# Transposing DMAs for the tokens of a graph attention, and a new order in the middle phase

## The edit

First phase: ScalarE now makes the high part of the normalised tokens (z_high) and GpSimd the low part (z_low), both in SBUF; eight transposing DMAs a step put them into zT_high and zT_low, which have two buffers. Normalisation runs three steps ahead of the attention instead of two, the input has three buffers, the loops begin a step earlier. TensorE's transposes, their PSUM buffer and the two evacuations are gone; the result of probabilities times values (pv_ps) has two buffers. Middle phase: VectorE normalises the probabilities directly behind the row maximum, ahead of a key chunk's low part; on TensorE the rows' attention part comes last in the step. The buffer indices (s.i % 3, o3[t % 2]) are left out below where nothing else changes.

```diff
@@ -142,8 +142,10 @@
         rstd = a.sb("rstd", [P, TILES], F32)
         nmean = a.sb("minus_mean", [P, TILES], F32)
         nmr = a.sb("minus_mean_rstd", [P, TILES], F32)
-        zh = a.sb("zT_high", [P, KC, TOK], F16)
-        zl = a.sb("zT_low", [P, KC, TOK], F16)
+        znh = a.sb("z_high", [P, TILES, D], F16)
+        znl = a.sb("z_low", [P, TILES, D], F16)
+        zh = a.sb("zT_high", [P, 2, KC, TOK], F16)
+        zl = a.sb("zT_low", [P, 2, KC, TOK], F16)
         qh = a.sb("q_high", [P, 2, KC, TOK], F16)
         ql = a.sb("q_low", [P, 2, KC, TOK], F16)
@@ -164,14 +166,13 @@
         on = a.sb("out_norm", [P, 2, D], F32)
         x1b = a.sb("x1_out", [P, 2, TILES, D], F32)
-        zT_ps = a.ps("zT_ps", [P, TOK])
         pr_ps = [a.ps(f"proj_ps{n}", [P, TOK]) for n in range(2)]
         s_ps = a.ps("score_ps", [P, 2 * 512])
         p_ps = a.ps("pT_ps", [P, 2 * 512])
-        o_ps = a.ps("pv_ps", [P, 512])
+        o_ps = [a.ps(f"pv_ps{n}", [P, 512]) for n in range(2)]
         s3 = s_ps[:, 512 - KC * P:512 + KC * P].rearrange("p (j c) -> p j c", j=NJ)
         p3 = p_ps[:, 0:NJ * P].rearrange("p (j c) -> p j c", j=NJ)
-        o3 = o_ps[:, 0:HEADS * VW].rearrange("p (h c) -> p h c", h=HEADS)
+        o3 = [o[:, 0:HEADS * VW].rearrange("p (h c) -> p h c", h=HEADS) for o in o_ps]
         sem = a.sem
...
@@ -194,9 +195,10 @@
         pv_done, rs_done, o_done, x1_done = sem("pv_done"), sem("rs_done"), sem("o_done"), sem("x1_done")
         x1_out = [sem("x1_out0"), sem("x1_out1")]
         NP = 2 * KC + TILES
-
-
-        FIRST, LAST = -1, STEPS
+        ZT = 16 * 2 * TILES
+
+
+        FIRST, LAST = -2, STEPS
         block = ctx.enter_context(nc.Block())
@@ -213,17 +215,22 @@
             for n in range(2):
                 sp.dma_start(adjb[n * NODES:(n + 1) * NODES, :].rearrange("q (g k) -> q g k", g=GPS),
                              adj_v[0]).then_inc(adj_in, 16)
-            sp.dma_start(xin[:, 1], x_v[1]).then_inc(x_in[1], 16)
+            for n in (1, 2):
+                sp.dma_start(xin[:, n], x_v[n]).then_inc(x_in[n], 16)
+
+            def turn(s):
+
+                reach(sp, proj_done, NP * (s.i - 1))
+                for t in range(TILES):
+                    c = slice(P * t, P * t + P)
+                    sp.wait_ge(zl_done, TILES * s.i + t + 1)
+                    sp.dma_start_transpose(out=zh[:, s.par, :, c], in_=znh[:, t, :]).then_inc(zT_in, 16)
+                    sp.dma_start_transpose(out=zl[:, s.par, :, c], in_=znl[:, t, :]).then_inc(zT_in, 16)
             def body(s):
-                ahead, prev = s.plus(2), s.plus(-1)
-                if 0 <= s.b and ahead.b < STEPS:
-
-                    sp.wait_ge(z_done, TILES * (s.i + 1))
-                    sp.wait_ge(xres_done, s.i + 1)
-                    sp.dma_start(xin[:, s.par], x_v[ahead.i]).then_inc(x_in[s.par], 16)
-                if ahead.b < STEPS:
+                ahead, prev, ah, far = s.plus(2), s.plus(-1), s.plus(3), s.plus(4)
+                if s.b >= -1 and ahead.b < STEPS:
                     reach(sp, mask_done, s.i + 2)
                     for n in range(2):
@@ -232,7 +239,15 @@
                 if prev.b >= 0:
                     sp.wait_ge(x1_done, TILES * (prev.i + 1))
                     sp.dma_start(x1_v[prev.i], x1b[:, prev.par]).then_inc(x1_out[prev.par], 16)
-
+                if s.b >= -1 and far.b < STEPS:
+
+                    sp.wait_ge(z_done, TILES * (s.i + 2))
+                    sp.wait_ge(xres_done, s.i + 2)
+                    sp.dma_start(xin[:, far.i % 3], x_v[far.i]).then_inc(x_in[far.i % 3], 16)
+                if ah.b < STEPS:
+                    turn(ah)
+
+            turn(Step(0, 0))
             all_steps(body, FIRST, LAST)
             for n in range(2):
                 sp.wait_ge(x1_out[n], 16 * (STEPS // 2))
@@ -278,6 +293,13 @@
                 g.tensor_tensor(sv, sv, mx[:, t % 2, :].unsqueeze(2).to_broadcast([P, HEADS, NODES]),
                                 ALU.subtract).then_inc(sub_done, 1)
+            def z_low(s, t):
+
+                pool.wait_ge(zh_done, TILES * s.i + t + 1)
+                if t == 0:
+                    reach(pool, zT_in, ZT * s.i)
+                g.tensor_tensor(znl[:, t, :], z[:, t, :], znh[:, t, :], ALU.subtract).then_inc(zl_done, 1)
+
             def residual(s, t):
                 pool.wait_ge(o_done, TILES * s.i + t + 1)
...
@@ -309,19 +331,28 @@
                     subtract(s, 1)
                 if tail:
                     residual(prev, 3)
+                if ah.b < STEPS:
+                    ln(ah)
                 if nx.b >= 1 and nx.b < STEPS:
                     add_bv(nx)
                 if main:
                     subtract(s, 2)
                 if ah.b < STEPS:
-                    ln(ah)
+                    z_low(ah, 0)
+                    z_low(ah, 1)
                 if main:
                     subtract(s, 3)
+                if ah.b < STEPS:
+                    z_low(ah, 2)
+                    z_low(ah, 3)
+                if main:
                     residual(s, 0)
                     residual(s, 1)
             pool.wait_ge(const_set, 2)
             ln(Step(0, 0))
+            for t in range(TILES):
+                z_low(Step(0, 0), t)
             pool.wait_ge(tops_done, NW + 1)
             g.partition_all_reduce(topa[:].rearrange("p a n -> p (a n)"), tops[:].rearrange("p a n -> p (a n)"),
                                    P, RMAX).then_inc(topall_done, 1)
@@ -336,13 +367,15 @@
                 if t == 0:
                     act.wait_ge(rstd_done, s.i + 1)
-                    reach(act, zT_done, KC * s.i)
-                s_.activation(z[:, t, :], xin[:, s.par, t, :], ACT.Identity, bias=nmr[:, t:t + 1],
+                    reach(act, zl_done, TILES * s.i)
+                s_.activation(z[:, t, :], xin[:, s.i % 3, t, :], ACT.Identity, bias=nmr[:, t:t + 1],
                               scale=rstd[:, t:t + 1]).then_inc(z_done, 1)
-            def zT_high(s, k):
-                act.wait_ge(zT_done, KC * s.i + k + 1)
-                s_.copy(zh[:, k, :], zT_ps[:]).then_inc(zTh_done, 1)
+            def z_high(s, t):
+                act.wait_ge(z_done, TILES * s.i + t + 1)
+                if t == 0:
+                    reach(act, zT_in, ZT * s.i)
+                s_.copy(znh[:, t, :], z[:, t, :]).then_inc(zh_done, 1)
             def proj_high(s, n):
                 act.wait_ge(proj_done, NP * s.i + n + 1)
@@ -365,16 +398,10 @@
                 s_.copy(pth[:, t % 2], p3).then_inc(pTh_done, 1)
             def body(s):
-                prev, nx, ah = s.plus(-1), s.plus(1), s.plus(2)
-                main, proj, norm, tail = 0 <= s.b < STEPS, nx.b < STEPS, ah.b < STEPS, prev.b >= 0
-                turn = 0 < nx.b < STEPS
-                if turn:
-                    zT_high(nx, 0)
-                    zT_high(nx, 1)
+                prev, nx, ah = s.plus(-1), s.plus(1), s.plus(3)
+                main, proj, norm, tail = 0 <= s.b < STEPS, 0 <= nx.b < STEPS, ah.b < STEPS, prev.b >= 0
                 if tail:
                     pT_high(prev, 3)
-                if turn:
-                    zT_high(nx, 2)
                 if main:
                     exp(s, 0)
                 if proj:
@@ -394,6 +421,8 @@
                     normalise(ah, 0)
                     normalise(ah, 1)
                     normalise(ah, 2)
+                    z_high(ah, 0)
+                    z_high(ah, 1)
                 if proj:
                     proj_high(nx, 5)
                 if main:
@@ -402,6 +431,8 @@
                     proj_high(nx, 6)
                 if norm:
                     normalise(ah, 3)
+                    z_high(ah, 2)
+                    z_high(ah, 3)
                 if proj:
                     proj_high(nx, 7)
                 if main:
@@ -417,10 +448,9 @@
             first = Step(0, 0)
             for t in range(TILES):
                 normalise(first, t)
-            zT_high(first, 0)
+            for t in range(TILES):
+                z_high(first, t)
             for n in range(NW):
-                if n + 1 < KC:
-                    zT_high(first, n + 1)
                 act.wait_ge(scales_done, 1)
                 s_.activation(wh[:, n].rearrange("p k n -> p (k n)"), wst[:, n].rearrange("p k n -> p (k n)"),
                               ACT.Copy, scale=cscale[:, n:n + 1]).then_inc(wh_done, 1)
@@ -433,9 +463,9 @@
             v = nc.vector
             def stats(s):
-                dve.wait_ge(x_in[s.par], 16 * (s.turn + 1))
+                dve.wait_ge(x_in[s.i % 3], 16 * (s.i // 3 + 1))
                 for t in range(TILES):
-                    last = v.bn_stats(stat[:, t, :], xin[:, s.par, t, :])
+                    last = v.bn_stats(stat[:, t, :], xin[:, s.i % 3, t, :])
                 last.then_inc(bn_done, 1)
                 dve.wait_ge(bn_done, s.i + 1)
...
@@ -484,25 +510,19 @@
             def divide(s, t):
```

(73 more changed lines are left out.)

## The computation

```
x = x + gnn(layernorm(x), adj)           # softmax(q k^T / sqrt(32) + beta*adj, masked) v
hs = layernorm(x); n = ln(hs)*g1 + b1
scores = sigmoid(n @ Wr + br); picked = the 10 lowest per graph
merged = where(picked, attention(n) @ Wo + bo, (n + scores*pooled) @ Wm + bm)
h = hs + merged
x = x + h + gelu(ln(h) @ W1 + bf1) @ W2 + bf2
```

## The kernel as it stood

| what | value |
| --- | --- |
| time, median of 3 runs | 1929.24 us (1927.69 to 1934.13) |
| profiled execution: its own time / its span | 1933.25 us / 1931.5 us |
| TensorE, VectorE, ScalarE, GpSimd busy, share of the span | 92%, 63%, 37%, 21% |
| first phase, 105 to 490 us (385.00 us): TensorE, VectorE, ScalarE, GpSimd busy | 372.97, 296.14, 197.26, 239.00 us |
| middle phase, 560 to 980 us (420.00 us): the same | 366.12, 301.69, 175.87, 46.68 us |
| first phase, GpSimd: 128x384 addition L288, mean; subtraction of the row maximum L278, mean | 997 ns; 1472 ns |
| middle phase, transposing DMA (128x384 float16), from issue to landing, median | 2.4 us |

### Profiler output for the unedited kernel

The page is one execution under the profiler, slowest core; times in us unless marked ns, Lnnn a source line. Parts: engine busy times, 40 slices in busy tenths (PEclk is TensorE's granted clock), DMA queues, the critical chain, the costliest instruction groups (busy, mean ns, idle before and its releaser), DMA issues. The chain is left out here.

```text
span 1931.5 us, 50202 instructions
## 1 busy us (share of the span) xinstructions
PE 1776.9 (92%) x21550; PEld 1073.1 (56%) x21550; DVE 1223.5 (63%) x2547; ACT 723.1 (37%) x1210; POOL 408.3 (21%) x473
## 2 busy tenths in 40 slices
PE   5999999999945999999999958999999999999999
PEld 2666666666632566666666635555555555555554
DVE  5777777777747677777777637555555555555554
ACT  3454545455413434444444314222222222222221
POOL 3566666565530110101010000000000000000000
PEclk9999999999957999999999977999999999999999
DMA  3112121211042222223222042222222222222210
GB/s 106 57 44 76 46 74 46 74 46 58 35 136 56 49 85 65 85 67 84 67 83 55 30 150 70 69 68 68 68 69 67 72 81 74 65 65 65 66 33 33
DMA packets 195303, 130.84 MB, mean 68 GB/s; under 512 B 132131, under 2 KB 194598, under 8 KB 195110
## 3 DMA queue, kind: packets, MB, share of 16 engines
q1 hardware_dynamic: 195110, 128.00, 23.1%
HBM read 65.04 MB, written 37.75 MB: 53 GB/s over the span
## 5 line engine op out<-in xcount | busy, mean ns | idle before, releaser
L898 ACT ACTIVATE mlp_act<-mlp_u_ps,mlp_u_bias,mlp_u_scale 128x512 f32<-128x512 f32 x192 | 149.2, 777 | 500.8 <-PE mlp_u_ps L1075 500.8
L977 DVE TENSOR_SCALAR mlp_act_high<-mlp_act,mlp_act_scale 128x512 f16<-128x512 f32 x192 | 93.3, 486 | 337.4 <-ACT mlp_act L898 297.1
L1092 PE MATMUL mlp_y_ps<-mlp_w_high,mlp_act_high 128*128 128x384 f16 x768 | 250.4, 326 | 0.7 <-DVE mlp_w_low L969 0.7
L1093 PE MATMUL mlp_y_ps<-mlp_w_low,mlp_act_high 128*128 128x384 f16 x768 | 250.4, 326 | 0.0
L1094 PE MATMUL mlp_y_ps<-mlp_w_high,mlp_act_low 128*128 128x384 f16 x768 | 250.4, 326 | 0.0
L1073 PE MATMUL mlp_u_ps<-mlp_zT_high,mlp_w_high 128*128 128x512 f16 x576 | 219.6, 381 | 5.6 <-DVE mlp_w_low L1050 5.6
L1074 PE MATMUL mlp_u_ps<-mlp_zT_low,mlp_w_high 128*128 128x512 f16 x576 | 219.5, 381 | 0.0
L1075 PE MATMUL mlp_u_ps<-mlp_zT_high,mlp_w_low 128*128 128x512 f16 x576 | 219.3, 381 | 0.0
L979 DVE SCALAR_TENSOR_TENSOR mlp_act_low<-mlp_act,mlp_act_scale,mlp_act_high 128x512 f16<-128x512 f32 x192 | 144.2, 751 | 6.9
L851 POOL TENSOR_SCALAR mlp_minus_mean<-mlp_mean_var 128x4 f32<-128x4 f32 x16 | 3.7, 233 | 639.8 <-DVE mlp_mean_var L942 639.8
L278 POOL TENSOR_TENSOR gnn_scores<-gnn_scores,gnn_row_max 128x768 f32<-128x768 f32 x64 | 94.2, 1472 | 167.1 <-DVE gnn_row_max L477 167.1
(11 more groups left out here) (332 smaller groups left out, 4711.5 us busy)
## 6 DMA issues: line engine op xcount, KB each, us to landing
gnn_x_in<-in_x_dram SPq DMA_DIRECT2D x16, 768.0 KB, 4.5
x_dram<-gnn_x_out SPq DMA_DIRECT2D x16, 768.0 KB, 4.3
mix_x_in<-x_dram SPq DMA_DIRECT2D x16, 768.0 KB, 6.1
h_dram<-mix_h_out SPq DMA_DIRECT2D x16, 768.0 KB, 4.5
mlp_h_in<-h_dram SPq DMA_DIRECT2D x16, 768.0 KB, 4.7
mlp_x_in<-x_dram SPq DMA_DIRECT2D x16, 768.0 KB, 6.2
out_dram<-mlp_out SPq DMA_DIRECT2D x16, 768.0 KB, 3.6
mlp_w_staging<-in_L_ffn_W_dram SPq DMA_DIRECT2D x6, 768.0 KB, 9.8
```

Of the source, the lines that this page charges most:

```text
L898: s_.activation(act32[:, c % 2, :], u_ps[c % BANKS][:], ACT.Gelu, bias=ubias[:, c:c + 1], scale=us[:, 0:1]).then_inc(gelu_done, 1)
L1092: mm(y, ah[:, c % RING, tk], w2h[:, c, :], start=c == 0, stop=False)
L1093: mm(y, ah[:, c % RING, tk], w2l[:, c, :], start=False, stop=False)
```

## Timing with the edit

New time over old: 0.9737, so faster.

The changed kernel took 1879.66 us (median of 4 runs, 1878.51 to 1882.05) against 1930.72 us before (4 runs, 1927.69 to 1934.13): a ratio of 0.9737, 95% interval 0.9716 to 0.9757, about 51 us faster.

A forecast was written before the change was run, and what follows sets the result against it. The prediction took TensorE to bound the first two phases, busy 97% of 105 to 490 us. Its terms summed as 1929 - 40 (first phase) - 22 (middle phase) + 3 (longer start) = 1870 us, range 1848 to 1900.

The forecast's parts named there:

- -40: First phase: 48 us at most leave TensorE's queue, some 8 us come back as new waits; 40 us counted.
- -22: Middle phase: dividing first brings the probabilities forward by an estimated 1.7 us; 22 of 29.2 us of TensorE's waits counted.
- +3: Start: 3 us longer, because GpSimd's subtractions stand ahead of the scales.
- The transposes off TensorE: First phase: 26.5 us of transposes go, with 14.5 us of buffer waits and most of 7.2; 48 us at most.
- The second attention buffer: First phase: it removes most of TensorE's 7.2 us of waits on the divided rows.
- What comes back in the loop: First phase: some 8 us return as new waits, since the row-maximum subtraction shares GpSimd with the new work.
- The longer start: Start: 3 us added, as GpSimd's subtractions stand ahead of the scales.
- The middle phase: Earlier division counted at 22 of 29.2 us of waits; rows' attention part saves perhaps 3 of 4.4, not counted.
- the rows' part: Middle phase: rows' attention part last saves perhaps 3 of 4.4 us waiting for values; result needed soon after, nothing counted.
- The fear that VectorE's low part of the key chunk, now later, would hold the next projection: Middle phase: the later key chunk may hold the next projection a little; one reason for counting 22 of 29.2 us.
- GpSimd as the way to a slower kernel: GpSimd's 22 us delay row-maximum subtraction by 4 us or more in 16 steps: about 1935 us; chance of slower 0.04.

## Afterwards

### Why the prediction was right, and where only by offsetting errors

The main cause is as forecast: TensorE bounded both phases, and its queue lost work and waits. The first phase's loop became 32.5 us shorter and the middle phase 36.8 us, while the start became 16.4 us longer; together -52.9 us of the profiled spans, 1931.5 to 1878.6. The forecast of 1870 us named -40, -22 and +3. Three of its terms were mis-sized, in both directions.

**The transposes off TensorE: right.** Three groups of 0.59 us in each of 15 steps, 26.5 us, went, and so did the recorded waits of 0.60 us a step for their buffer and 0.33 us for the divided rows. Steps of about 31.5 us became 28.74 us where no new gap fell into them: 2.76 us, of which 1.77 + 0.60 + 0.33 = 2.70 are these. Over 15 steps that is 41 of the 48 us that the forecast took at most. Part of the waits that the forecast added lay elsewhere: of 14.5 and 7.2 us 11.0 and 6.1 fell between the first and the last score product, the rest into the start and the tail.

**The second attention buffer: wrong reason.** The forecast gave it 7.2 us of waits. With one buffer put back the kernel took 1878.30 us against 1879.66, and the waits did not return but for 1.4 us. What had made TensorE wait was, by the order in VectorE's queue, the transposes' evacuations ahead of the division; they went with the transposes. No run changed them alone.

**What comes back in the loop: right size, wrong place.** The forecast gave back 8 us because GpSimd would be late with the row-maximum subtraction. TensorE never waited for that. Instead it shows 10.1 us of gaps with no releaser, against 2.4 before, at multiples of about 127 matmuls with their loads. Leaving out the transposing DMAs from step 4 on left 8.2 us of them, so the DMAs are not what makes them. Moving one projection of nine 512-column products between the short ones cut them to 4.9 us and the kernel to 1871.59 us. That the gaps belong to TensorE's instruction supply is shown by the trace's own records of it: 16,384-byte instruction packets come once in 127 matmuls, and each of the 12 gaps ends 2.3 to 3.0 us after one started. Only 12 of 87 such packets have a gap behind them, where TensorE started more matmuls in the 1.2 us after the packet's start (64 against 18 on average). That the old transposes and their waits had spaced the short products out is the likely reason why the kernel before had fewer gaps; no run tests it.

**The longer start: the step that failed.** The forecast was +3 us, for GpSimd's subtractions ahead of the scales; that part measured 4.1 us. It missed that the extra step of lead puts step 1's normalisation into the engines' queues ahead of the first evacuations, and step 2's between them: TensorE waited 5.87 and 3.85 us with both projection buffers full, and its clock stood at 0.59 and 0.50 of full speed in the five-microsecond windows in which the waits ended. With the lead taken back the first scores started at 48.6 instead of 60.9 us. That is no better kernel, though: without the lead TensorE waited 46.4 us for transposes, the loop took 526.5 us instead of 456.8, and the kernel 1934.82 us, as much as before the change. So in this order of work the transposing DMAs gain nothing without the lead.

**The middle phase: right cause, too small.** The forecast took 22 of 29.2 us for the earlier division and 3 of 4.4 for the rows' part. All but 4.8 and all of the second went, and each wait removed was worth about 0.2 us beyond its recorded idle time. With the division put back alone the step took 31.44 us instead of 29.59, with the rows' part put back alone 30.11; the two differences, 1.85 and 0.52 us, make up the whole way from the old step of 31.96 us. The fear that VectorE's low part of the key chunk, now later, would hold the next projection did not come true: no new wait of that kind is recorded in the steps. The rows' result, now last, is waited for only twice, 1.8 us in all, at the phase's end.

**GpSimd as the way to a slower kernel** did not occur: from 225 to 345 us it was busy 90.82 of 120.00 us, and none of TensorE's waits names it.

### What to carry to other kernels

When work leaves the engine that bounds a phase, read its queue again in the new order: a wait that vanishes may have been spacing out short products, and one projection of nine long products moved between them was worth 8 us here. A step more of lead has to be paid at the start, so look at what its first pass puts ahead of the first evacuation; but take it back only if the transfers still land in time, since here that cost 70 us to save 12. In an in-order queue, put work whose result nobody needs soon behind work that another engine waits for, here the key chunk's low part behind the division.

### What was not expected of the hardware

- TensorE's gaps without a releaser, up to 1.54 us, at multiples of about 127 matmuls with their loads, each 2.2 to 3.0 us behind the start of a 16,384-byte instruction packet; with or without transposing DMAs, and fewer when a long projection lies between short products.
- A wait on TensorE costs more than its recorded idle time: 1.85 us a step for 1.66 recorded, 0.52 for 0.32. And waits of 4 to 6 us were followed by stretches at the lower clock: three 512-column products took 1.28 us instead of 0.65.
- The eight transposes of a step filled SyncE's queue for 12 us and more, 1.25 us each and 2.2 us at times (313.43 to 325.67 us without the step of lead, 296.10 to 308.94 us with it). In the middle phase the same kind of transfer landed in 2.4 us; eight of them go one after the other.
